# Two power tables of a state-space convolution: built on GpSimd during the stage before, or on VectorE inside the stage that uses them

## What was changed

`modulate` no longer builds anything of `s4d`: the GpSimd code for the powers and for tables 0 and 1 is gone, and with it the arguments `powers` and `first_tables`. All four tables are one tensor of the scope of `s4d`. VectorE builds tables 0 and 1 at the start of `s4d`, ahead of table 2. GpSimd makes the powers at the start of `s4d`, after the first kernel weights, in the still unused tensor S; VectorE waits for them behind table 1, and ScalarE ahead of its first copy. In `modulate` the correction product (`minus_r`, `fb_parts`) contracts over 2 partitions in place of 128 of which 126 hold zeros, so that fewer elements are set and copied.

```diff
--- before.py
+++ after.py
@@ -1153,12 +1153,10 @@
                     turn(n, n % 2)
 
 
-def modulate(nc, sem, const, a, W, root_table, powers, first_tables, X, dram):
+def modulate(nc, sem, const, a, W, root_table, X, dram):
 
 
     scope, sb, ps = phase_scope(nc)
-    GP = PART // 2
-    PIECE = 16
     with scope:
         u = sb("mod_u", [P, 2, DV])
         xt = sb("mod_xt", [P, 2, D])
@@ -1169,17 +1167,15 @@
         wb = sb("mod_wb", [P, VC, D])
         gain = sb("mod_gain", [P, D])
         offset = sb("mod_offset", [P, D])
-        fbg = sb("mod_fbg", [P, 2 * D])
+        fb = sb("mod_fb", [2, 2 * D])
+        fbg = sb("mod_fbg", [2, 2 * D])
         fb_high = sb("mod_fb_high", [2, 2 * D], F32R)
-        fb_parts = sb("mod_fb_parts", [P, 2 * D], F32R)
+        fb_parts = sb("mod_fb_parts", [2, 2 * D], F32R)
         is_low = sb("mod_is_low", [2, 1])
-        minus = sb("mod_minus", [P, P])
-        minus_r = sb("mod_minus_r", [P, P], F32R)
+        minus = sb("mod_minus", [2, P])
+        minus_r = sb("mod_minus_r", [2, P], F32R)
         eps2 = sb("mod_eps2", [P, 1])
         part = sb("mod_part", [P, 2, D])
-        fb = part.rearrange("p b d -> p (b d)")[0:2]
-        M = sb("mod_M", [P, 2, 2, GP, PIECE])
-        by_power = M.rearrange("p a b k w -> p (a b) (k w)").rearrange("p (a b) n -> p a b n", a=2)
         stats = sb("mod_stats", [P, 2, 6])
         mv = sb("mod_mv", [P, 2, 2])
         rstd = sb("mod_rstd", [P, 2])
@@ -1210,52 +1206,16 @@
             @block.gpsimd
             def _(pool):
                 nc.gpsimd.memset(eps2[:], EPS * EPS)
-                nc.gpsimd.memset(minus[:], 0.0)
+                nc.gpsimd.memset(minus[:], -1.0)
                 nc.gpsimd.memset(is_low[:], 1.0)
-                nc.gpsimd.memset(fbg[:], 0.0)
                 pool.drain()
-                nc.gpsimd.memset(minus[0:2], -1.0)
-                nc.gpsimd.tensor_copy(fb_parts[:], fbg[:])
                 nc.gpsimd.memset(is_low[0:1], 0.0).then_inc(s["signs_made"], 1)
-                pool.drain()
                 pool.wait_ge(s["norm_in"], 32)
                 pool.wait_ge(s["fb_in"], 16)
-                nc.gpsimd.tensor_tensor(fbg[0:2, D:2 * D], fb[:, 0:D], offset[0:2], ALU.mult)
-                nc.gpsimd.tensor_tensor(fbg[0:2, 0:D], fb[:, 0:D], gain[0:2], ALU.mult)
+                nc.gpsimd.tensor_tensor(fbg[:, D:2 * D], fb[:, 0:D], offset[0:2], ALU.mult)
+                nc.gpsimd.tensor_tensor(fbg[:, 0:D], fb[:, 0:D], gain[0:2], ALU.mult)
                 pool.drain()
-                nc.gpsimd.tensor_tensor(fbg[0:2, D:2 * D], fbg[0:2, D:2 * D], fb[:, D:2 * D], ALU.add).then_inc(s["fb_scaled"], 1)
-                pool.wait_ge(s["tables_in"], 32)
-                g = nc.gpsimd
-                once = W[:, LEVELS]
-                for left, right, out in ((once, once, powers[:, 0]), (powers[:, 0], once, powers[:, 1]), (powers[:, 0], powers[:, 0], powers[:, 2])):
-                    for part in range(2):
-                        g.tensor_tensor(by_power[:, 0, part], left[:, part], right[:, part], ALU.mult)
-                        g.tensor_tensor(by_power[:, 1, part], left[:, part], right[:, 1 - part], ALU.mult)
-                    pool.drain()
-                    g.tensor_tensor(out[:, 0], by_power[:, 0, 0], by_power[:, 0, 1], ALU.subtract)
-                    g.tensor_tensor(out[:, 1], by_power[:, 1, 0], by_power[:, 1, 1], ALU.add)
-                    pool.drain()
-
-                def step(Q, at, level, first, w, to):
-
-                    for part in range(2):
-                        g.tensor_tensor(M[:, part, :, :, 0:w], Q[:, :, :, first:first + w],
-                                        W[:, level, part, at].unsqueeze(1).unsqueeze(3).broadcast_to([P, 2, GP, w]), ALU.mult)
-                    pool.drain()
-                    g.tensor_tensor(Q[:, 0, :, to:to + w], M[:, 0, 0, :, 0:w], M[:, 1, 1, :, 0:w], ALU.subtract)
-                    last = g.tensor_tensor(Q[:, 1, :, to:to + w], M[:, 0, 1, :, 0:w], M[:, 1, 0, :, 0:w], ALU.add)
-                    pool.drain()
-                    return last
-
-                for t, Q in enumerate(first_tables):
-                    at = slice(GP * t, GP * (t + 1))
-                    g.tensor_copy(Q[:, :, :, 0], root_table[:, :, at])
-                    pool.drain()
-                    step(Q, at, LEVELS, 0, 1, P)
-                    for level in range(LEVELS):
-                        n = 1 << level
-                        for first in range(0, n, PIECE):
-                            step(Q, at, level, first, min(n, PIECE), n + first)
+                nc.gpsimd.tensor_tensor(fbg[:, D:2 * D], fbg[:, D:2 * D], fb[:, D:2 * D], ALU.add).then_inc(s["fb_scaled"], 1)
 
             @block.vector
             def _(dve):
@@ -1296,9 +1256,9 @@
                 dve.wait_ge(s["signs_made"], 1)
                 nc.vector.tensor_copy(minus_r[:], minus[:])
                 dve.wait_ge(s["fb_scaled"], 1)
-                nc.vector.tensor_copy(fb_high[:], fbg[0:2])
+                nc.vector.tensor_copy(fb_high[:], fbg[:])
                 dve.drain()
-                nc.vector.scalar_tensor_tensor(fb_parts[0:2], fb_high[:].bitcast(F32), is_low[:, 0:1], fbg[0:2], ALU.mult, ALU.subtract).then_inc(s["fb_ready"], 1)
+                nc.vector.scalar_tensor_tensor(fb_parts[:], fb_high[:].bitcast(F32), is_low[:, 0:1], fbg[:], ALU.mult, ALU.subtract).then_inc(s["fb_ready"], 1)
                 dve.wait_ge(s["wh_high"], 1)
                 nc.vector.tensor_tensor(wf_parts[:, 1, :, D:2 * D], wb[:], wf_parts[:, 0, :, D:2 * D].bitcast(F32), ALU.subtract).then_inc(s["w_split"], 1)
                 stats_of(0, 0)
@@ -1395,7 +1355,7 @@
 KROW = 2 * P
 
 
-def s4d(nc, sem, const, a, W, root, powers, first_tables, X, dram):
+def s4d(nc, sem, const, a, W, root, X, dram):
 
     scope, sb, ps = phase_scope(nc)
     GP = PART // 2
@@ -1412,11 +1372,12 @@
     BLOCKS = CHUNKS // BLOCK
     BOTH = 2 * GP
     with scope:
-        Q = first_tables + [sb(f"s4_Q{k}", [P, 2, GP, P + 1]) for k in range(2, RING)]
+        Q = sb("s4_Q", [P, RING, 2, GP, P + 1])
         S = sb("s4_S", [P, 2, 2, CHUNKS + 1, BOTH])
         QT = sb("s4_QT", [P, 2, 4, P])
         M = sb("s4_M", [P, 2, 2, 2, GP, PIECE])
         R = M.rearrange("p a b c k w -> p (a b c k w)")
+        powers = sb("s4_powers", [P, POWERS - 1, 2, PAIRS])
         turn = sb("s4_turn", [P, BLOCK, 2, 2, BOTH])
         hankel = sb("s4_hankel", [P, LOADS, SIDE, P])
         yT = sb("s4_yT", [P, 4, P])
@@ -1433,7 +1394,7 @@
         ksp = ps("s4_ksp", [P, P])
         x_by_channel = X[:].rearrange("p c d -> p (c d)").rearrange("p (d c) -> p d c", c=CHUNKS)
         s = {n: sem("s4_" + n) for n in (
-            "skip_in", "row_set", "Kz_ready", "Q_ready", "turned", "QT_ready", "U_done", "UT_ready", "U_turned", "U_copied", "turn_ready",
+            "skip_in", "row_set", "Kz_ready", "Q_ready", "turned", "QT_ready", "U_done", "UT_ready", "U_turned", "U_copied", "powers_made", "turn_ready",
             "K_done", "K_row", "K_stored", "h_in0", "h_in1", "h_in2", "h_in3", "h_used", "S_ready", "y_done", "yT_ready", "y_turned",
             "y_copied", "y_stored")}
         YG = PART // OUT
@@ -1523,6 +1484,17 @@
 
                 pool.drain()
                 kernel_weights(0)
+                once = W[:, LEVELS]
+                for left, right, out in ((once, once, powers[:, 0]), (powers[:, 0], once, powers[:, 1]), (powers[:, 0], powers[:, 0], powers[:, 2])):
+                    for part in range(2):
+                        nc.gpsimd.tensor_tensor(S[:, 0, part, 1:1 + PAIRS // BOTH, :].rearrange("p c n -> p (c n)"), left[:, part], right[:, part], ALU.mult)
+                        nc.gpsimd.tensor_tensor(S[:, 1, part, 1:1 + PAIRS // BOTH, :].rearrange("p c n -> p (c n)"), left[:, part], right[:, 1 - part], ALU.mult)
+                    pool.drain()
+                    for part, op in ((0, ALU.subtract), (1, ALU.add)):
+                        last = nc.gpsimd.tensor_tensor(out[:, part].rearrange("p (c n) -> p c n", n=BOTH), S[:, part, 0, 1:1 + PAIRS // BOTH, :],
+                                                       S[:, part, 1, 1:1 + PAIRS // BOTH, :], op)
+                    pool.drain()
+                last.then_inc(s["powers_made"], 1)
                 for g in range(PARTS):
                     if g:
                         kernel_weights(g)
@@ -1541,18 +1513,18 @@
                     def products(level, first, w, slot):
 
                         for part in range(2):
-                            v.tensor_tensor(M[:, slot, part, :, :, 0:w], Q[b][:, :, :, first:first + w],
+                            v.tensor_tensor(M[:, slot, part, :, :, 0:w], Q[:, b, :, :, first:first + w],
                                             W[:, level, part, at].unsqueeze(1).unsqueeze(3).broadcast_to([P, 2, GP, w]), ALU.mult)
 
                     def sums(to, w, slot):
 
```

(26 more changed lines are left out.)

## The computation

```python
x = layernorm(x_text, g_norm_in, b_norm_in)
scale_in, shift_in = split(c_t @ W_film_in + b_film_in, 2)
x = x * (1.0 + mod_gate * scale_in) + mod_gate * shift_in
# s4d:
dtA = exp(log_dt)[:, None] * (A_re + 1j * A_im)
dC = C * (exp(dtA) - 1.0) / A
K = 2.0 * einsum('dn,dnl->dl', dC, exp(dtA[:, :, None] * arange(L))).real
y = causal_convolution(x, K) + x * D_skip
```

## Where the time went without the edit

| | |
|---|---|
| measured, median of 3 runs | 4092.89 us (4087.82 to 4093.82) |
| profiled execution, its own time | 4093.82 us |
| its span | 4092.0 us |
| TensorE busy | 3136.8 us (77%) |
| VectorE busy | 3013.2 us (74%) |
| ScalarE busy | 2241.5 us (55%) |
| GpSimd busy | 1561.5 us (38%) |
| `modulate`, about | 1857 to 2059 us of the span |
| `s4d`, about | 2060 to 2580 us of the span |

### Profiler output for the unedited kernel

The page is one execution under the profiler, slowest core; times in us unless marked ns, Lnnn a source line. Parts: engine busy times, 40 slices in busy tenths (PEclk is TensorE's granted clock), DMA queues, the critical chain, the costliest instruction groups (busy, mean ns, idle before and its releaser), DMA issues. The chain is left out here.

```text
span 4092.0 us, 53285 instructions
## 1 busy us (share of the span) xinstructions
PE 3136.8 (77%) x16624; PEld 1983.5 (48%) x16624; DVE 3013.2 (74%) x7501; ACT 2241.5 (55%) x2905; POOL 1561.5 (38%) x1275
## 2 busy tenths in 40 slices
PE   7545857878786688777978777599999999746776
PEld 3222424444443344445755554377777777612333
DVE  7699999999999999975579986234444444469996
ACT  4575959898986898861133332133333333247774
POOL 0024636665564556656201000213333322206664
PEclk9756878888877787888989988799999999868887
DMA  8700000000000000003214334544344443331111
GB/s 320 267 7 8 10 7 12 10 10 12 9 10 9 10 9 10 9 6 106 81 38 97 90 88 98 152 124 128 118 127 127 129 127 103 95 86 36 54 44 55
DMA packets 264316, 290.46 MB, mean 71 GB/s; under 512 B 55452, under 2 KB 177438, under 8 KB 263012
## 3 DMA queue, kind: packets, MB, share of 16 engines
q1 hardware_dynamic: 240728, 254.05, 20.7%
q10 hardware_dynamic: 20268, 18.34, 1.6%
q0 software_dynamic: 3040, 14.94, 0.9%
HBM read 218.82 MB, written 68.45 MB: 70 GB/s over the span
## 5 line engine op out<-in xcount | busy, mean ns | idle before, releaser
L1094 PE MATMUL up<-ctx,attnT 128*128 128x384 f32 (+1 forms) x1664 | 713.7, 585 | 41.6 <-ACT attnT L966 41.6
L1066 PE MATMUL score<-KT,q 64*128 64x512 f32 (+1 forms) x1792 | 388.4, 527 | 377.5 <-ACT S L928 279.6
L823 DVE MAX8 cand<-S 128x8 f32<-128x146 f32 (+1 forms) x2816 | 601.2, 296 | 57.6 <-ACT S L928 38.6
L782 POOL TENSOR_TENSOR S<-S 128x512 f32<-128x512 f32 (+1 forms) x224 | 424.6, 1928 | 351.5 <-DVE S L828 351.5
L1094 PEld LDWEIGHTS up<-ctx,attnT 128*128 128x128 f32 (+1 forms) x1664 | 365.6, 230 | 314.4 <-issue 154.8
L828 DVE SCALAR_TENSOR_TENSOR S<-S,tops,E 128x3202 f32<-128x3202 f32 x128 | 472.8, 3757 | 14.6 <-ACT E L957 14.6
L1066 PEld LDWEIGHTS score<-KT,q 64*128 64x128 f32 x1792 | 175.5, 239 | 580.1 <-ACT S L928 435.2
L928 ACT ACTIVATE S<-score 128x1024 f32<-128x1024 f32 (+1 forms) x448 | 402.8, 931 | 89.4 <-PE score L1066 88.8
L2163 DVE TENSOR_TENSOR ff_gelu<-ff_whole,ff_gelu 128x512 fp32r<-128x512 f32 x128 | 99.4, 777 | 429.7 <-ACT ff_gelu L2290 429.7
L935 ACT ACTIVATE E<-S,below 128x3202 bf16<-128x3202 f32 x128 | 379.6, 2966 | 38.6 <-DVE below L865 17.7
L957 ACT ACTIVATE E<-S,ebias 128x3202 f32<-128x3202 f32 x128 | 376.2, 2964 | 22.5 <-DVE S L828 12.4
(11 more groups left out here) (378 smaller groups left out, 5890.7 us busy)
## 6 DMA issues: line engine op xcount, KB each, us to landing
s_hankel<-scratch_K SPq DMA_DIRECT2D x128, 256.0 KB, 4.4
ff_w_low<-scratch_w1l SPq DMA_DIRECT2D x112, 256.0 KB, 2.6
ff_w_low<-scratch_w2l SPq DMA_DIRECT2D x112, 256.0 KB, 2.7
xt_prep<-in_x SPq DMA_DIRECT2D x8, 1024.0 KB, 8.3
scratch_xt<-xt_prep SPq DMA_DIRECT2D x8, 1024.0 KB, 8.2
next_prep<-in_ffn_w_t POOLq DMA_DIRECT2D x8, 1024.0 KB, 11.3
q<-scratch_qt SPq DMA_DIRECT2D x128, 64.0 KB, 1.9
mod_xt<-in_x_turned SPq DMA_DIRECT2D x32, 256.0 KB, 2.7
```

The lines of the kernel that those rows point to most:

```text
L782: nc.gpsimd.tensor_tensor(S[:, b, 0, chunk(j)], S[:, b, 0, chunk(j)], S[:, b, 1, chunk(j)], ALU.add).then_inc(s["summed01"], 1)
L823: nc.vector.max(cand[:, h, 8 * k:8 * k + 8], S[:, b, h, k * SEG:min((k + 1) * SEG, G)])
L1066: last = nc.tensor.matmul(score[bank(p, j)][:, e, 0:w], lhsT=q[at, b, part, h // 2, :], rhs=KT[at, h // 2, chunk(j)], start=(part == 0), s ...
L1094: last = nc.tensor.matmul(up[:, 0:DV], lhsT=attnT[0:w, e, c - 4 * g, :], rhs=ctx[0:w, c, :], start=(c == 0), stop=(c == GC - 1))
```

## On the chip

The kernel now needs 0.8% more time.

| | before | after |
|---|---|---|
| median | 4091.26 us (4 runs, 4087.82 to 4093.82) | 4124.26 us (4 runs, 4123.17 to 4125.81) |
| ratio, 95% interval | | 1.008 (1.0063 to 1.0096) |
| profiled execution, its own time | 4093.82 us | 4118.62 us |
| its span | 4092.0 us | 4116.8 us |

The kernel became slower by about 33 us; the interval makes that 26 to 39 us. The forecast was 4114 us, with a range up to 4122. Two more executions of the changed kernel, the profiled one (4118.62 us) and one of 4120.25 us, are not among the four of the table and lie inside that range; the median of all six is 4123.21 us.

What follows compares the result with a forecast made beforehand. TensorE was taken to bound modulation and VectorE the state-space stage; 38.4 us of added tables less 17.1 us of idle time gave 21.3 us, so 4092.9 + 21.3 = 4114 us, range 4107 to 4122.

Steps and rivals of the forecast that it cites:

- emptying GpSimd in the modulation stage gains nothing: Modulation stage: TensorE sets the pace, busy 45.96 of 50 us beside GpSimd and 45.18 without; no gain.
- 38.4 us of tables would be cut by 17.1 us of VectorE idle time: Start of the state-space stage: added tables fill VectorE's idle time before the first carry, which starts 21.3 us later.
- VectorE and not the states would come last: Ahead of the first carry: second group's states there at about 2116, before VectorE ends its third table at 2117.6.
- each table costs 19.2 us: State-space stage: VectorE's time per table, from its first table before the change: 2096.29 - 17.13 - 2059.94.
- hold nobody: Start of the state-space stage: GpSimd's 18 operations for the powers, at most 0.75 us each, end by about 2077, delaying nobody.
- the engines stand as before once the carry starts: Rest of the state-space stage: both engines as before, the chain ends with VectorE and TensorE, next stage waits at the barrier.
- The rival, that later waits take up the delay: VectorE's other two waits, 16.8 us together, and a shorter modulation start give near 4090 us; within 0.2% got 0.04.

## Looking back

### Why the prediction of about 21 us was too small

The forecast named the direction and the path, and missed in size: +21.3 us forecast, about +33 us measured (interval 26 to 39). The stage in which it happens grew by 30.2 us in the profiles.

- **That emptying GpSimd in the modulation stage gains nothing** was right. TensorE did 205 instructions in 50 us with GpSimd busy and with it idle, and modulation took 202.3 us before and 202.2 after.
- **That 38.4 us of tables would be cut by 17.1 us of VectorE idle time** was right. The first carry is where VectorE first needs the gathered states. Before, it started 36.35 us after the stage's start, 17.13 of them idle. With both tables on VectorE and the powers kept in the modulation stage it started at 58.3 us (+22.0), and the kernel took 4108.54 us against 4090.28. With one table moved alone it started at 39.8 us (+3.5), and the kernel took 4095.31 us. That VectorE and not the states would come last was right too: in the changed kernel the states were copied by 2124.3 and VectorE ended its third table at 2127.5.
- **That each table costs 19.2 us** was right for a table that VectorE builds with GpSimd's powers elsewhere (19.1 to 19.3 us in four kernels; 20.2 us for the first table where only one was moved, with a first copy about 1 us longer) and wrong for the changed kernel's first table, which took 28.2 us. This is the term that was mis-sized.
- **That the powers on GpSimd "hold nobody"** was the step that failed. It counted only who waits for their result, and missed what they do to the instructions beside them. They also ended at 2079.4 and not at the forecast 2077, as GpSimd's operations grew too (up to 1.17 us where they were at most 0.75).
- **That the engines stand as before once the carry starts** was right: from the first carry to the end of the stage it is 487.7 us, against 488.3. The rival, that later waits take up the delay, fell with it: VectorE's wait ahead of the last carry, nearly all of those later waits, is 18.9 us, against 16.6 before.

The main cause of the measured outcome: VectorE, which sets the pace of the state-space stage, got two tables more ahead of its first carry, of which idle time absorbed 17 us, and the 18 GpSimd operations that make the powers, beside the first table, slowed it by about 8 us. The carry moved by 30.9 us and the stage grew by 30.2. The slowing is shown by comparing kernels. With the powers made in the stage before, the first table takes 19.3 us; with them beside it 28.2 us; with them made twice 36.6 us. Of the 8.9 us between the first two, 1.06 us lie in the table's first small copy (1.38 against 0.32 us), which is over before the first power begins, so the powers account for some 7.9 us. That fits the kernel before with only the powers moved into the stage, where the first copy took 0.23 us and the table grew by 7.9 us. The sum is then 21.3 + 7.9 + 1.1 = 30.3 us, against the 30.2 us by which the stage grew.

Why the same kind of GpSimd work did no harm a stage earlier can be read from the kernel before. These are VectorE's groups in modulation, first from 1884 to 1969 (beside GpSimd's tables), then from 1969 to 2054 (GpSimd idle):

```profile
L1279 DVE SCALAR_TENSOR_TENSOR mod_part<-mod_xt,mod_mv,mod_film 128x512 f32<-128x512 f32 x15 | 10.9, 729 | 0.0
L1272 DVE TENSOR_TENSOR mod_uT<-mod_tp,mod_uT 128x384 fp32r<-128x384 f32 x15 | 8.4, 558 | 11.1 <-ACT mod_uT L1328 11.1
```

```profile
L1279 DVE SCALAR_TENSOR_TENSOR mod_part<-mod_xt,mod_mv,mod_film 128x512 f32<-128x512 f32 x15 | 10.9, 729 | 0.0
L1272 DVE TENSOR_TENSOR mod_uT<-mod_tp,mod_uT 128x384 fp32r<-128x384 f32 x15 | 8.4, 558 | 11.1 <-ACT mod_uT L1328 11.1
```

Each of these has one large input from PSUM (`mod_film`, `mod_tp`) and one from SBUF, and their means are the same to the nanosecond. The 18 operations of the powers themselves did no harm there either: in the changed kernel with them put back into modulation they took 13.0 us (1880.65 to 1893.62), in place of 15.8 beside the table, and the same two groups of VectorE beside them (two instructions of each) took 728 and 558 ns. The table's 512-element products and 256-element sums have both inputs in SBUF, and grew from 687 to 872 ns and from 418 to 567 ns on average. The Trainium skill, "SBUF — State Buffer", section "Who interferes with whom", says that a VectorE instruction with two SBUF inputs contends with a GpSimd instruction that reads SBUF, and one with at most one SBUF input, outside the modes that use both ports, does not. By that rule the trace agrees on both sides, with 872 against 687 ns in the one stage and 729 against 729 in the other. No run changed the kind of inputs by itself, so the operand form as the cause is argued from these rows and the page, and not isolated.

Two things stay open. The table's first small copy takes 1.28 to 1.38 us in three kernels and 0.23 to 0.37 in three others. In the changed kernel it ends at 2061.81, right behind this GpSimd instruction, which ends at 2061.75:

```profile
2060.77 0.98 POOL L1458 MEMSET s_Kz<- 128x1040 f32 x1
```

In all three kernels with the long copy it ends 0.06 us after this memset; in the other three it is over before the memset starts or within 0.11 us of its start. So the copy seems to be held by the memset, but no run changed that, and what decides it is open. It costs about 1 us.

The differences of whole kernels are open to a few microseconds as well: 33.0 us where the stage grew by 30.2, or 18.3 where it grew by 20.7. The stages outside this one took 3561.8 us in the profile after and 3567.2 in the one before, and the profiled execution of the changed kernel (4118.62 us) was 5.6 us shorter than the median, so the sizes above are taken from the stage.

### What to carry to other kernels

Work that is moved onto the engine that sets the pace costs its length less the idle time ahead of the next point where that engine waits for another; read that wait from the timeline before adding up. Work on GpSimd for which nobody waits is still not free: ask what the pace-setting VectorE runs beside it, and try GpSimd's SBUF arithmetic beside VectorE instructions that read one input from PSUM, as the kernel before had it, or in VectorE's idle time. A duration read from a row holds for the company in which it was measured.

### What the hardware showed that was not expected

GpSimd's and VectorE's SBUF arithmetic slow each other: VectorE's 512-element product went from 687 to 872 ns on average, and GpSimd's 256-element product from at most 740 to as much as 1169 ns. GpSimd's stretch of 18 operations, 2063.6 to 2079.4, is 15.8 us long and costs VectorE 7.9 us, about half its length; a second such stretch of 17.1 us cost 8.4 us. VectorE's instructions in modulation, which read one input from PSUM, did not grow beside the same kind of GpSimd work (729 ns with it and without it, and 558).
